# Products of ones ahead of the first input, taps loaded on GpSimd's queue, and nine residual buffers in the last stage

### What is the reference?

```python
xm = dwconv(x, w7, b7, 3) + dwconv(x, w5, b5, 2) + dwconv(x, w3, b3, 1)   # x: 16 x 64 x 256 x 256, float32
y = mean(xm, axis=(2, 3))
y = relu(y @ fc1_w.T + fc1_b)
y = sigmoid(y @ fc2_w.T + fc2_b)
out = einsum('nchw,oc->nohw', xm * y[:, :, None, None], w1x1) + b1x1 + x
```

### What was edited?

It has three parts. TensorE runs six products of a 128x128 tile of ones, 512 columns each, ahead of the first convolution; their result is used by nothing. The three small loads of the filters' taps go from SyncE's and ScalarE's queues to GpSimd's, behind the memset of the ones, and GpSimd clears the staging memory before the two tables. The last stage gets nine residual buffers in place of seven: the two new ones lie in the memory of the boxes (grown from six to eight) and of the tap tables, the buffers are taken in another order, and the loads into them are issued at other points; the adds of tile TAIL - 2 are also moved ahead of the next input's split.

```diff
--- before.py
+++ after.py
@@ -34,7 +34,7 @@
     WIN = 2 * ROWS
     XS = 5
     HS = 3
-    BS = 6
+    BS = 8
     Z = 4 * NB
     REG = HC * NB
 
@@ -62,9 +62,12 @@
         xT = nc.alloc_sbuf_tensor_at("xT", [P, XS * XN], f32, offset=room)
         hi = nc.alloc_sbuf_tensor_at("hi", [P, HS, XN], f32r, offset=room + 4 * XTN)
         lo = nc.alloc_sbuf_tensor_at("lo", [P, XS, XN], f32r, offset=room)
-        boxes = sb("boxes", [P, BS, 2 * BOX])
-        whi = sb("whi", [P, 2, 2 * TAB], f32r)
-        wlo = sb("wlo", [P, 2, 2 * TAB], f32r)
+
+        room2 = -(-nc.sbuf_base // 32) * 32
+        late2 = sb("late2", [P, BS * 2 * BOX + 8 * TAB])
+        boxes = nc.alloc_sbuf_tensor_at("boxes", [P, BS, 2 * BOX], f32, offset=room2)
+        whi = nc.alloc_sbuf_tensor_at("whi", [P, 2, 2 * TAB], f32r, offset=room2 + 4 * BS * 2 * BOX)
+        wlo = nc.alloc_sbuf_tensor_at("wlo", [P, 2, 2 * TAB], f32r, offset=room2 + 4 * BS * 2 * BOX + 16 * TAB)
         xres = sb("xres", [P, 4, Z])
         zT = sb("zT", [P, Z])
         sums = sb("sums", [P, C])
@@ -147,7 +150,7 @@
         tz_done = sem("tz_done")
         mix_done = sem("mix_done")
         out_done = sem("out_done")
-        NR = 7
+        NR = 9
         res_loaded = [sem("res_loaded%d" % b) for b in range(NR)]
 
         out_pooled = [sem("out_pooled%d" % b) for b in range(4)]
@@ -177,12 +180,15 @@
             return (lo_pool, by_pool) if p in pool_pairs else (lo_vec, p + 1 - by_pool)
 
 
-        RES = [xres[:, k] for k in range(4)] + [late[:, Z * k:Z * k + Z] for k in (0, 1, 3)]
+
+        RES = ([xres[:, k] for k in range(4)] + [late[:, Z * k:Z * k + Z] for k in (0, 1, 3)]
+               + [late2[:, Z * k:Z * k + Z] for k in range(2)])
+        assert BS * 2 * BOX == Z and 8 * TAB == Z
         TAIL = LAST * STEPS
         assert TAIL % 4 == 0
         res_buf, loads, pooled, stores = [], [0] * NR, [0] * NR, [0] * NR
         for u_ in range(N * STEPS):
-            late_order = (0, 1, 2, 4, 3, 5, 6)
+            late_order = (0, 1, 4, 7, 5, 6, 2, 8, 3)
             b_ = u_ % 4 if u_ < TAIL else late_order[(u_ - TAIL) % NR]
             loads[b_] += 1
 
@@ -248,8 +254,6 @@
         @block_.sync
         def _(sp):
             sp.dma_start(first_raw[0], first[0]).then_inc(first_loaded[0], 16)
-            for dst, src in ((k7, w7[:, 0]), (k5, w5[:, 0])):
-                sp.dma_start(dst, src).then_inc(kern_loaded, 16)
             sp.dma_start(first_raw[1], first[1]).then_inc(first_loaded[1], 16)
 
             def load_x(p):
@@ -307,19 +311,21 @@
                 if t == N * STEPS - 1:
 
                     sp.wait_ge(conv_done, 2 * NP - 6)
-                    load_res(TAIL + 3)
                 if u >= 0:
                     load_res(u + 3)
                 if t in (STEPS // 4, STEPS // 2, 3 * STEPS // 4):
                     load_res(t * 4 // STEPS - 1)
 
+
+            sp.wait_ge(wlo_done, NP)
+            load_res(TAIL + 3)
+            sp.wait_ge(conv_done, 2 * NP - 2)
             load_res(TAIL + 4)
-
-            sp.wait_ge(conv_done, 2 * NP - 2)
-            load_res(TAIL + 5)
             sp.wait_ge(conv_done, 2 * NP)
+            for u in range(TAIL + 5, TAIL + 8):
+                load_res(u)
             for u in range(TAIL, N * STEPS):
-                load_res(u + 6)
+                load_res(u + 8)
             for b in range(NR):
                 sp.wait_ge(out_stored[b], 16 * stores[b])
                 if pooled[b]:
@@ -328,8 +334,10 @@
         @block_.gpsimd
         def _(pool):
             nc.gpsimd.memset(ones[:, :], 1.0).then_inc(consts_made, 1)
+            for dst, src in ((k7, w7[:, 0]), (k5, w5[:, 0]), (k3, w3[:, 0])):
+                pool.dma_start(dst, src).then_inc(kern_loaded, 16)
+            nc.gpsimd.memset(stage, 0.0).then_inc(stage_zeroed, 1)
             nc.gpsimd.memset(whi[:, :, :].bitcast(f32).rearrange("p a e -> p (a e)"), 0.0).then_inc(tabs_zeroed, 1)
-            nc.gpsimd.memset(stage, 0.0).then_inc(stage_zeroed, 1)
             nc.gpsimd.memset(wlo[:, :, :].bitcast(f32).rearrange("p a e -> p (a e)"), 0.0).then_inc(tabs_zeroed, 1)
 
 
@@ -415,7 +423,6 @@
 
             col = lambda v: v.rearrange("(c a) -> c a", a=1)
             act.dma_start(patch(0), blocks[0, 0]).then_inc(x_loaded[0], 16)
-            act.dma_start(k3, w3[:, 0]).then_inc(kern_loaded, 16)
             act.wait_ge(consts_made, 1)
             nc.scalar.activation(gate[:, 0:1], ones[:, 0:1], ACT.Copy).then_inc(act_warm, 1)
             act.wait_ge(act_warm, 1)
@@ -538,14 +545,18 @@
 
             for t in range(N * STEPS):
                 u = t - STEPS
+
+                if t == N * STEPS - 2:
+                    add(u, 0)
+                    add(u, 1)
                 if 2 * t + 2 < NP:
                     x_hi(2 * t + 2)
                     x_lo(2 * t + 2)
-                if u >= 0:
+                if u >= 0 and t != N * STEPS - 2:
                     add(u, 0)
                 if 2 * t + 3 < NP:
                     x_hi(2 * t + 3)
-                if u >= 0:
+                if u >= 0 and t != N * STEPS - 2:
                     add(u, 1)
                 if (t + 1) % STEPS and u >= 0:
                     z_in(u + 1, 0)
@@ -632,6 +643,11 @@
 
                 need(pe, out_done, 2 * STEPS * (n - 1))
                 mm(ps_se[:, 0:R], ones[:, :], part[:, :], start=True, stop=True).then_inc(se_sum, 1)
+
+
+            pe.wait_ge(consts_made, 1)
+            for _ in range(6):
+                mm(ps_mix[:, 3], ones[:, :], bass.AP(ones, 0, [[P, P], [0, 4], [1, P]]), start=True, stop=True)
 
             for p in range(NP):
                 u = p // 2 - STEPS
```

### Where does the old version spend its time?

The page is one execution under the profiler, slowest core; times in us unless marked ns, Lnnn a source line. Parts: engine busy times, 40 slices in busy tenths (PEclk is TensorE's granted clock), DMA queues, the critical chain, the costliest instruction groups (busy, mean ns, idle before and its releaser), DMA issues.

```text
span 439.3 us, 8081 instructions; the slowest of 8 cores (434.7 to 439.3 us)
## 1 busy us (share of the span) xinstructions
PE 392.7 (89%) x3344; PEld 256.9 (58%) x3344; DVE 274.3 (62%) x267; ACT 120.0 (27%) x327; POOL 111.9 (25%) x121
## 2 busy tenths in 40 slices
PE   1999999999999999999999999999998669887840
PEld 1778887887778876666666666666665212222200
DVE  3547444353534427996478675776653899997661
ACT  1134344343434343333333333333332000000000
POOL 5322212121121231444434434343333000000000
PEclk9999999999999999999999999999999696675565
DMA  6688565456447546889998999989978899999997
GB/s 177 144 221 253 179 223 182 136 209 203 138 141 263 184 127 225 275 251 283 306 316 284 301 295 319 326 301 310 296 279 263 288 346 280 333 330 317 317 397 287
DMA packets 38153, 113.17 MB, mean 258 GB/s; under 512 B 5092, under 2 KB 21092, under 8 KB 30180
## 3 DMA queue, kind: packets, MB, share of 16 engines
q1 hardware_dynamic: 32148, 78.38, 59.6%
q10 hardware_dynamic: 3664, 17.49, 11.0%
q0 software_dynamic: 2304, 16.78, 9.6%
HBM read 78.32 MB, written 34.31 MB: 256 GB/s over the span
## 4 chain that ended last, share of the span: by engine, by line
PE 78%; DMA 10%; DVE 6%; issue 1%; POOL 1%; DVEq 1%; ACT 0%; SPq 0%; POOLq 0%; ACTq 0%
PE ps_conv L605 67%; PE ps_mix L626 10%; DMA out_tiles<-xres 5%; DMA xres<-in_residual 4%; DVE zT L475 2%; DMA Y<-in_L_conv_w 2%; DVE late L475 2%; DVE xres L483 1%; DVE late L483 1%; PE ps_conv L626 1%; DVEq L48 1%; ACT Y L405 0%; POOL xres L346 0%; POOL Y L337 0%; POOL wlo L365 0%
## 5 line engine op out<-in xcount | busy, mean ns | idle before, releaser
L405 ACT ACTIVATE Y<-ps_conv,cbias 128x512 f32<-128x512 f32 x128 | 91.8, 733 | 208.5 <-PE ps_conv L605 193.5
L605 PE MATMUL ps_conv<-hi,whi 64*128 64x512 f32 (+1 forms) x768 | 117.9, 419 | 9.1 <-DVE hi L460 9.1
L460 DVE CAST hi<-xT 128x1089 fp32r<-128x1089 f32 x64 | 53.2, 831 | 105.6 <-PE ps_conv L605 63.1
L605 PE MATMUL ps_conv<-hi,wlo 64*128 64x512 f32 (+1 forms) x768 | 116.0, 414 | 0.9 <-POOL wlo L365 0.9
L605 PE MATMUL ps_conv<-lo,whi 64*128 64x512 f32 (+1 forms) x768 | 116.2, 415 | 0.0
L605 PEld LDWEIGHTS ps_conv<-hi,whi 64*128 64x128 f32 (+1 forms) x768 | 80.0, 189 | 41.0 <-ACT Y L405 13.0
L365 POOL TENSOR_TENSOR wlo<-boxes,whi 128x256 fp32r<-128x256 f32 x64 | 56.3, 880 | 163.4 <-ACT whi L394 163.2
L605 PEld LDWEIGHTS ps_conv<-hi,wlo 64*128 64x128 f32 (+1 forms) x768 | 81.4, 190 | 22.4 <-POOL wlo L365 1.6
L605 PEld LDWEIGHTS ps_conv<-lo,whi 64*128 64x128 f32 (+1 forms) x768 | 81.3, 189 | 21.2
L626 PE MATMUL ps_mix<-zT,w 32*64 32x512 f32 x768 | 64.8, 695 | 10.8 <-DVE zT L475 8.2
L466 DVE TENSOR_TENSOR lo<-xT,hi 128x1089 fp32r<-128x1089 f32 x48 | 64.8, 1350 | 1.7
(11 more groups left out here) (46 smaller groups left out, 41.6 us busy)
## 6 DMA issues: line engine op xcount, KB each, us to landing
xT<-in_blocks SPq DMA_DIRECT2D x63, 544.5 KB, 6.5
xres<-in_residual SPq DMA_DIRECT2D x26, 1024.0 KB, 12.2
out_tiles<-xres POOLq DMA_DIRECT2D x16, 1024.0 KB, 11.0
out_tiles<-xres ACTq DMA_DIRECT2D x8, 1024.0 KB, 19.0
boxes<-slides_scratch SPq DMA_DIRECT2D x124, 64.0 KB, 5.5
late<-in_residual SPq DMA_DIRECT2D x6, 1024.0 KB, 17.0
out_tiles<-late ACTq DMA_DIRECT2D x6, 1024.0 KB, 18.5
out_tiles<-xres ACTq DMA_DIRECT2D x4, 512.0 KB, 9.9
```

Of the source, the lines that this page charges most:

```text
L405: nc.scalar.activation(kept(n, c + a, h), ps_conv[:, (2 * p + a) % 4].rearrange("p (j m k) -> p m k j", j=JB, k=2), ACT.Identity, bias=cbi ...
L460: nc.vector.tensor_copy(hi[:, p % HS], patch(p)).then_inc(hi_done, 1)
L605: last = mm(ps_conv[:, (2 * p + a) % 4], taps, window, start=(k == 0 and rb == 0 and s == 0), stop=(k == 2 and rb == 1 and s == 2))
```

### How fast was the old version?

| what | value |
|---|---|
| median of 3 runs | 441.5 us (441.1 to 443.34) |
| the profiled execution, its time | 441.08 us |
| the profiled execution, span of the slowest core | 439.3 us (the others 434.7 to 439.2) |
| TensorE / VectorE busy | 89% / 62% of the span |
| first product of the convolutions | starts at 9.06 us |
| first store of slides is issued | 12.25 us |
| last convolution's product ends | 339.0 us |
| last stage: idle of VectorE before adds, ended by residual loads | 10.5 us (0.16 + 1.38 + 1.64 + 1.76 + 1.95 + 1.30 + 2.31) |
| last add ends | 429.4 us |
| DMA, mean over the span | 258 GB/s, 113.17 MB |

### Faster or slower?

About level: a run takes 0.41% less time than it did.

| | before | after |
|---|---|---|
| median time, 20 runs each | 441.08 us | 438.7 us |
| ratio to before | | 0.9959, 95% interval 0.9942 to 0.9976 |
| span, mean of the eight cores, in the timed runs | 436.8 us (31 later runs) | 434.5 us |
| the profiled execution, its time | 441.08 us | 443.34 us |
| the profiled execution, slowest core | 439.3 us | 441.6 us |

The kernel is faster by 0.4%, which is 1.8 us of 441.08. The medians are over all executions, while ratios and mean spans leave out the slow ones, some per cent longer, that occur whatever the kernel, so a ratio is not the quotient of two medians. The profiled execution after is not a typical one: with 443.34 us it is the longest of those that the ratio rests on. Its start and its last stage can be read; its span can't be compared.

What follows compares the result with a forecast made beforehand. The prediction took the start as bound by TensorE's slow pace and the taps' way through memory, the last stage by DMA. It summed 441.5 - 2 (start) - 2.5 (last stage) = 437.0 us, range 433.5 to 440.0 us.

Steps and rivals of the forecast that it cites:

- The 2 us from the start: Start: third pair about 1 us earlier from the warm-up, 1 to 1.5 us from earlier taps; 2 us reach the convolutions' end.
- The floor under the start: Start: the third pair needs taps sent through memory, reaching ScalarE at 22.72 us, so warm-up alone can't gain 4 us.
- The warm-up itself: Start: the first channel pair runs at about half pace, some 4 us too much; products of ones ahead gain about 1 us.
- The last stage: Last stage: DMA-bound, full from 350 to 430 us; earlier loads fill holes at its ends and take back about 2.5 us.
- the holes at the ends: Last stage, before 350 us and last ten us: DMA shares 0.84, 0.88, 0.66, holding 1.6, 1.2 and 2.7 us.
- a way to the other side: Added loads delay the previous stage's last stores; with a start 2 us later and memory rate a per cent lower, 443.5 us.
- The transfer of a gain in the start to the end: Third pair to last stage: TensorE doesn't wait, so all of the start's 2 us reaches the end of the convolutions.

### Why was the prediction wrong?

The change was forecast 4.5 us faster, 2 us from the start and 2.5 us from the last stage. It is 1.8 us faster (ratio 0.9959, 0.9942 to 0.9976). The main cause of what was measured: the changes of the last stage alone give 3.8 us (0.9913, 0.9881 to 0.9945, with the start left as it was), because the data of that stage move at 343 GB/s in place of 327, and the changes of the start give nothing and most likely cost. Alone these made 1.0017 (0.9989 to 1.0044), and the sum of the two parts, 0.87% less 0.17%, is 0.7% where the whole gave 0.4%; the three intervals allow for that difference. The forecast missed to opposite sides in its two terms, so it is in part luck that the 438.7 us lie within the range forecast, 433.5 to 440.0 us.

**The 2 us from the start: wrong, and the step that decided.** The prediction made them up of about 1 us from the warm-up and 1 to 1.5 us from taps (the filters' weights, from which the third pair's tables are built) that arrive earlier on GpSimd's queue. The taps came later: the sum of the taps starts at 10.2 us in place of 8.0 us in the mean of the cores. In all four kernels with the taps on that queue it is 10.1 to 10.2 us, in all four with the old places 7.8 to 8.0 us. About half of that is made good, since the sums and copies behind it run quicker, but the first table cut from the boxes (the pieces read back from memory) is still begun at 22.9 us in place of 21.7 us. The part from the warm-up isn't there either: with the three loads back in their old places and the products of ones kept, the third pair is emptied from 28.2 us in the mean, before from 28.5 us, and the time is 0.9941 (0.9916 to 0.9967), no better than the 0.9913 of the last stage's changes alone.

The prediction took the waiting of the taps behind the input for the fault of the two queues. In the new order both ready tables and the second input are issued ahead of the last of the taps, and they share the 16 DMA engines with them whatever the queue. In the mean of the eight cores the loads of the 7x7, 5x5 and 3x3 taps took 6.6, 6.8 and 7.6 us from issue to landing, before 5.1, 6.1 and 5.5 us. On the slowest core the 3x3 taps, which come last, are issued at 2.5 us in place of 1.2 us and take 8.1 us in place of 6.3 us. The Trainium skill, "DMA: Bandwidth & Descriptors", section "SWDGE vs HWDGE vs iDMA", says that GpSimd's descriptors are built by software and that the hardware path of SyncE and ScalarE sets up faster. These landings agree in direction. Queue and order were moved together in every run, so how much each has of the 2.2 us is open, and the trace can't show that it was the queue.

**The floor under the start: right.** The prediction said that the warm-up alone can't pull the third pair, the first one whose tables are not ready from the host, past the taps' way through memory. With the taps' loads put back and the products of ones kept, one core had finished both ready pairs at 20.5 us, and waited 1.97 us for the third pair's table, whose boxes came at 21.99 us. Without the products of ones the time is the same (0.9945 against 0.9959, intervals overlapping).

**The warm-up itself: only half seen.** The prediction took it that once the products of ones had brought TensorE's pace up, it would stay. It held for twelve products (1.77 us for 2.93 us). The cost of the slow first pair was also put too high, at some 4 us: its three groups of twelve took 2.93, 2.93 and 2.77 us, at full pace they take 1.77, 1.77 and 1.67 us, which is 3.4 us less. Behind a wait of 1.4 to 2.7 us for the first wlo table (the rest part of the first pair's table) the next twelve were slow again, wholly or in part, on all but one of the sixteen cores of the two kernels with the products of ones, late taps and nothing in the wait; behind 0.54 to 0.67 us they weren't. With the waits filled by more products of ones the same twelve took 1.77 us on every core. The granted clock on the slowest core says the same, 0.58 in the mean from 11 to 22 us, a mixture of its two levels, 1.2 and 2.4 GHz (from:to, length, busy us of TensorE, its weight loads, VectorE, ScalarE, GpSimd, then granted clock, DMA share and GB/s):

```profile
5.00:11.00 6.00, 5.54 (x20) 2.35 (x18) 3.55 (x6) 0.83 (x2) 2.64 (x5) 1.00 0.67 169
11.00:22.00 11.00, 8.80 (x43) 7.63 (x45) 3.96 (x12) 0.18 (x1) 4.41 (x18) 0.58 0.60 145
```

The Trainium skill, "TensorE: Matmul & The Clock Gate", section "HAM oscillation — how this bites in real kernels", describes this: a wait between groups of products lets the clock fall, and the next group starts cold. The trace agrees, here behind a wait of 2.65 us. A core that stays slow through the second ready pair starts the convolutions' steady run some 3 us late (before, the third pair is emptied from 31.9 and 32.2 us on two cores and by 28.8 us on the others); of the eight cores two did before and three after.

**The last stage: right in sign, wrong in place and size.** The prediction said that the full stretch from 350 to 430 us can't get faster with more buffers and that the holes at the ends would give 2.5 us. The stage's changes alone gave 3.8 us. The hole in the last ten us stayed (share 0.76 before, 0.75 with the last stage's changes alone, means of the cores). The holes ahead of the gates, the scaling with which the second image's tiles begin, were filled (0.98 for 0.89 in the ten us before them). But against 1 MB less to load from there on stand 0.7 MB more of the earlier tiles' stores, which the prediction named only as a way to the other side; in all it is 30.0 MB for 30.2, some 0.7 us. The full stretch, from the gates to ten us before the end, got faster: 343 for 327 GB/s, and 27.6 MB take 3.9 us less at the higher rate. A DMA share of 0.98 was taken for a limit. Of the 5% more rate, 2% are the share (0.98 to 1.00); the rest is more bytes in the same busy time. With seven buffers in the new order the rate is 332 GB/s, the adds wait 6.5 us and the time is 0.9963; with nine they wait 0.1 us and it is 0.9913. So the two added buffers carry the larger part, roughly 2.2 of the 3.8 us, most likely by keeping loads and stores in flight that before waited for each other. That is argued from the waits; transfers in flight were not counted, and the mix changed a little too (12.2 MB of loads among the 30.0 MB, 13.2 of 30.2 before). Why the engines then move more bytes in the same busy time was not tried.

**The transfer of a gain in the start to the end: right as far as the end of the convolutions, and not tested further.** The prediction said that from the third pair on TensorE doesn't wait before the last stage. Before the change all eight cores empty their last pair 310.2 us after the third, whether they emptied the third from 26.4 or from 32.2 us, so a late start arrives whole at the end of the convolutions. In the six other kernels that were built it is 310.4 to 311.0 us in the mean of the cores. In the profiled execution of the whole change it is 311.9 us (315.1 us on one core); that is one execution, and no cause in the change was found for it. No run had a gain in the start that could be followed through the last stage.

### What carries over to other kernels?

Before a small load is moved to a free queue, list what is issued ahead of it on all queues: the queues share the DMA engines, and where the load heads the longest chain, issue it first (here the taps came 2.2 us earlier where all three loads were issued ahead of the second ready table, though the queue differed as well; an order with the taps ahead of everything was not tried). Warming up TensorE pays only if nothing interrupts the products before the stage that counts, so look for the next wait and for the chain that ends last behind it. And a DMA share near 1 is not a bound on the rate: compare GB/s, and if computing still waits for loads that wait for stores, more buffers can help.

### What did the runs show of the hardware?

The rate of queues that count as full isn't fixed: 327 GB/s at a share of 0.98, 343 GB/s at 1.00, for nearly the same bytes with two more buffers to load into. Before the change the granted clock is recorded as 1.00 from the first us on, while the products ran at half pace (2.93 us for twelve); in the start the durations of the products have to be read, not the clock. And waits of 1.4 to 2.7 us were enough to lose the pace on most cores, to a different degree on each: after a wait of 1.37 us on one core the next twelve took 1.77 us, after 1.65 us on a core of another kernel 2.93 us.
